# A masked attention with residual and layer norm: two attentions behind one score block, two items of other work behind the next

### What does this kernel compute?

```python
# x (8, 1024, 256) float32, adj (8, 1024, 1024) bool; 4 heads of 64
q, k, v = (split_heads(x @ W) for W in (Wq, Wk, Wv))
sim = jnp.einsum('bhid,bhjd->bhij', q, k) * 64 ** -0.5
sim = jnp.where(adj[:, None], sim, -jnp.finfo(sim.dtype).max)
attn = jax.nn.softmax(sim, axis=-1)
out = jnp.einsum('bhij,bhjd->bhid', attn, v)
out = merge_heads(out) @ Wo + bo
return layernorm(x + out)                   # over the last axis, eps 1e-5
```

### What was edited?

Attentions of two blocks are now done together behind the blocks with an even number, and the blocks with an odd number have no attention: the items, mostly two, stand directly behind the second maxima there. So the first item takes a bank that the block's first maxima used. The row sums and the normalisation ("norm") move to the blocks 2 and 6, among the attentions. A projection of the phase after next ("prj_early") takes the place of the first projection ("prj", 0). The transposition of the maxima goes behind the first value or projection item, or behind the output items. The last phase keeps single attentions at its end. The amount of arithmetic is the same. The hunks for GpSimd follow the same lists and are cut.

```diff
--- before.py
+++ after.py
@@ -29,45 +29,58 @@
 
 
 
-
+    end = last and pp == 1
     extra = {
-        0: {0: [("prj", 0)], 1: [("prj", 1)], 2: [("prj", 2), ("split", 0)], 3: [("v", 3)], 4: [("prj", 3)], 5: [("o", 0)],
-            6: [("o", 1), ("conv", 0)], 7: [("o", 2), ("split", 1)]},
-        1: {0: [("prj", 0)], 1: [("prj", 1), ("conv", 1)], 2: [("prj", 2)], 3: [("o", 3), ("dev", 0), ("conv", 2)],
-            4: [("prj", 3), ("dev", 1)], 5: [("v", 0), ("scale", 0)], 6: [("v", 1), ("scale", 2), ("scale", 4)],
-            7: [("v", 2), ("scale", 6), ("conv", 3)]},
+        0: {1: [("prj", 1), ("prj", 2)], 2: [("split", 0)], 3: [("v", 2), ("v", 3)], 5: [("o", 0), ("prj", 3)], 6: [("conv", 0)],
+            7: [("o", 1), ("prj_early", 0), ("split", 1)]},
+        1: {0: [("conv", 1)], 1: [("prj", 1), ("prj", 2)], 2: [("dev", 0)], 3: [("o", 2), ("o", 3)], 4: [("conv", 2)],
+            5: [("prj", 3), ("prj_early", 0), ("dev", 1), ("scale", 0)], 6: [("scale", 2), ("conv", 3)],
+            7: [("v", 0), ("v", 1), ("scale", 4), ("scale", 6)]},
     }[pp]
-    after = {0: {6: [("st", 0)]}, 1: {1: [("st", 1), ("st", 2)], 2: [("agg", 0)], 4: [("st", 3), ("agg", 1)]}}[pp]
+    after = {0: {6: [("st", 0)]}, 1: {0: [("st", 1)], 1: [("agg", 0)], 4: [("st", 2), ("st", 3)], 5: [("agg", 1)]}}[pp]
     if first:
 
-        extra = {0: [("prj", 0), ("conv", 3)], 1: [("prj", 1), ("split_w", 0)], 2: [("prj", 2)], 3: [("v", 3)],
-                 4: [("prj", 3), ("split", 0)], 6: [("conv", 0)], 7: [("split", 1)]}
+        extra = {0: [("conv", 3)], 1: [("prj", 0), ("prj", 1), ("prj", 2), ("split_w", 0)], 3: [("v", 3)], 5: [("prj", 3), ("split", 0)],
+                 6: [("conv", 0)], 7: [("prj_early", 0), ("split", 1)]}
         after = {}
-    if last and pp == 1:
-
-        extra = {0: [("o", 3)], 2: [("dev", 0), ("dev", 1)], 4: [("scale", 0), ("scale", 2)], 5: [("scale", 4), ("scale", 6)]}
-        after = {1: [("st", 1), ("st", 2)], 2: [("st", 3), ("agg", 0), ("agg", 1)]}
+    if end:
+
+        extra = {1: [("o", 2), ("o", 3)], 2: [("dev", 0)], 3: [("dev", 1)], 4: [("scale", 0), ("scale", 2)], 5: [("scale", 4), ("scale", 6)]}
+        after = {0: [("st", 1)], 1: [("agg", 0)], 2: [("st", 2), ("st", 3), ("agg", 1)]}
     blocks = []
     for n in range(8):
         order = [("mt", 0), ("max", (-1, 0)), ("max", (-1, 1))] if first and n == 0 else []
-        attention = [("att", n - 1)] if n else [("att_before", 7)]
-        if last and pp == 1 and n == 7:
+        if n == 0:
+            attention = [("att_before", 6), ("att_before", 7)]
+        elif end and n > 4:
+            attention = [("att", n - 1)]
+        else:
+            attention = [("att", n - 2), ("att", n - 1)] if n % 2 == 0 else []
+        if end and n == 7:
             order += [("s", (n, 0)), ("s", (n, 1)), ("norm_own", 0)] + attention
         else:
             order += [("max", (n, 0)), ("s", (n, 0)), ("s", (n, 1)), ("max", (n, 1))]
-            if n == 0 or n == (5 if pp else 4):
+            if n % 4 == row_sums_at(end):
                 order.append(("norm", n // 4))
             order += attention
-            if n % 4 == 3:
-                order.append(("mt", n // 4 + 1))
         if n % 4 == 0:
             order.append(("raw", 0 if n else 1))
         order += after.get(n, [])
-        if n % 4 == 1:
+        if n % 4 == row_sums_at(end):
             order.append(("l", 0 if n > 4 else 1))
-        order += extra.get(n, [])
+        items = extra.get(n, [])
+        if n % 4 == 3 and not (end and n == 7):
+
+            place = max(1, len([kind for kind, _ in items if kind == "o"])) if items else 0
+            items = items[:place] + [("mt", n // 4 + 1)] + items[place:]
+        order += items
         blocks.append(order)
     return blocks
+
+
+def row_sums_at(end):
+
+    return 1 if end else 2
 
 
 ORDERS = [phase_order(0), phase_order(1)]
@@ -97,7 +110,7 @@
 UNITS = ((0, 0), (1, 0), (1, 1), (0, 1))
 
 
-BANKS_OF = {"s": 2, "max": 2, "prj": 1, "mt": 1, "v": 1, "o": 1, "l": 1, "norm": 1, "norm_own": 1}
+BANKS_OF = {"s": 2, "max": 2, "prj": 1, "prj_early": 1, "mt": 1, "v": 1, "o": 1, "l": 1, "norm": 1, "norm_own": 1}
 
 
 class BankRing:
@@ -255,6 +268,8 @@
                 return S["mrow_done"], n_half(s, idx)
             if kind == "prj":
                 return S["prj_out"], n_prj(s + 1, idx)
+            if kind == "prj_early":
+                return S["prj_out"], n_prj(s + 2, idx)
             if kind == "v":
                 return S["v_ready"], n_four(b + 1 if pp else b, idx)
             if kind == "l":
@@ -268,6 +283,8 @@
         def present(kind, idx, pp, first, last):
             if kind == "prj":
                 return not last or pp == 0
+            if kind == "prj_early":
+                return not last
             if kind == "mt":
                 return not (last and pp == 1 and idx == 2)
             if kind == "max":
@@ -535,6 +552,8 @@
                             first_project(1, idx, banks[0])
                         elif kind == "prj":
                             project((s + 1) // 2, (pp + 1) % 2, idx, banks[0])
+                        elif kind == "prj_early":
+                            project(b + 1, pp, idx, banks[0])
                         elif kind == "v" and first and pp == 0:
                             first_values(idx, banks[0])
                         elif kind == "v":
@@ -891,9 +910,10 @@
                             exp(s, *idx, banks)
                         elif kind == "raw":
                             attention(s - idx, idx)
-                        elif kind == "prj":
-                            whole_part(s + 1, idx, banks[0])
-                            rounded_part(s + 1, idx)
+                        elif kind in ("prj", "prj_early"):
+                            target = s + 1 if kind == "prj" else s + 2
+                            whole_part(target, idx, banks[0])
+                            rounded_part(target, idx)
                         elif kind == "v":
                             values(b + pp, idx, banks[0])
                         elif kind == "l":
...
```

More of the change, by code:

```diff
@@ L1035, in body @@
                             deviation(b - 1, 0)
-                        if (pp, n) == (1, 3 if last else 5) and not first:
+                        if (pp, n) == (1, 4 if last else 6) and not first:
                             deviation(b - 1, 1)
@@ L1043, in body @@
                             sum_tile(s, n, 0)
-                        if n % 4 == 1 and s - f >= 0:
+                        if n % 4 == row_sums_at(last and pp == 1) and s - f >= 0:
                             ratio(n_half(s - f, f), queries)
@@ L1052, in body @@
                                 low_part(s + 1, idx)
+                            elif kind == "prj_early":
+                                low_part(s + 2, idx)
                             elif kind == "split":
@@ L1056, in body @@
                                 low_weights()
-                        if n % 4 == 2 and s - f >= 0:
+                        if n % 4 == row_sums_at(last and pp == 1) + 1 and s - f >= 0:
                             weigh(s - f, f)
```

### Where does the old version spend its time?

One profiled execution on the slowest core, in us unless ns is written; L12 is line 12 of the kernel. 1 busy time (PEld: TensorE's weight loads), 2 busy tenths in 40 slices (PEclk: granted clock), 3 DMA queues, 4 the chain that ended last, 5 costly groups with the idle time before them and its releaser, 6 DMA issues.

```text
span 844.8 us, 15279 instructions
## 1 busy us (share of the span) xinstructions
PE 825.4 (98%) x5134; PEld 462.7 (55%) x5134; DVE 748.5 (89%) x1845; ACT 583.9 (69%) x975; POOL 775.5 (92%) x497
## 2 busy tenths in 40 slices
PE   8899999999999999999999999999999999999986
PEld 4344565555655555655555555555565555655543
DVE  5789888899889999899889999889998899889966
ACT  5567767667866778758786678766787667865483
POOL 3399999999999999999999999999999999999694
PEclk9999999999999999999999999999999999999999
DMA  6021130010321005000050001401023000300022
GB/s 206 14 73 40 38 101 26 26 38 14 114 65 35 26 14 174 27 13 26 13 175 26 13 26 38 150 27 38 14 75 102 1 14 14 114 25 1 1 75 74
DMA packets 40556, 44.09 MB, mean 52 GB/s; under 512 B 1953, under 2 KB 36385, under 8 KB 40481
## 3 DMA queue, kind: packets, MB, share of 16 engines
q1 hardware_dynamic: 39936, 42.87, 15.9%
q10 hardware_dynamic: 544, 0.26, 0.1%
HBM read 34.73 MB, written 8.39 MB: 51 GB/s over the span
## 4 chain that ended last, share of the span: by engine, by line
PE 88%; DVE 6%; POOL 2%; ACT 2%; issue 1%; DMA 1%; SPq 0%; DVEq 0%; POOLq 0%; ACTq 0%
PE ot_ps L418 26%; PE ps L400 19%; PE ps L465 11%; PE ps L435 9%; PE ps L406 6%; PE ps L503 6%; PE ps L477 5%; PE ps L495 3%; DVE ps L631 3%; DVE ps L616 2%; PE ps L450 1%; PE ps L441 1%; POOL psums L1001 1%; PE ps L487 1%; DMA adj_u<-in_adj_dram 1%
## 5 line engine op out<-in xcount | busy, mean ns | idle before, releaser
L1001 POOL TENSOR_TENSOR psums<-psums,probs 128x1024 f32<-128x1024 f32 x188 | 448.6, 2386 | 17.9 <-ACT probs L785 6.5
L785 ACT ACTIVATE probs<-ps 128x512 f32<-128x512 f32 x512 | 290.4, 597 | 174.5 <-DVE ps L616 167.6
L631 DVE CUSTOM_DVE_ANT_0 ps<-ps,mask_n 128x512 f32<-128x512 f32 x512 | 342.8, 712 | 58.8 <-PE ps L435 54.3
L616 DVE SCALAR_TENSOR_TENSOR ps<-mask_t,ps 128x512 f32<-128x512 uint8 x512 | 321.9, 696 | 6.1 <-PE ps L406 6.1
L418 PE MATMUL ot_ps<-probs,v_sb 128*64 128x512 f32 x1024 | 247.9, 605 | 0.0
L400 PE MATMUL ps<-staged 64*128 64x512 f32 x1536 | 221.0, 392 | 3.8 <-ACT probs L785 3.0
L400 PEld LDWEIGHTS ps<-staged 64*128 64x128 f32 x1536 | 144.9, 185 | 35.7 <-ACT probs L785 6.4
L418 PEld LDWEIGHTS ot_ps<-probs,v_sb 128*64 128x64 f32 x1024 | 62.2, 136 | 118.3 <-issue 118.2
L435 PE MATMUL ps<-staged 64*128 64x512 f32 x512 | 114.2, 444 | 3.4 <-DVE mx L631 2.2
L406 PE MATMUL ps<-mrow,sel 64*128 64x512 f32 x512 | 102.0, 392 | 0.4 <-DVE mrow L646 0.4
L986 POOL TENSOR_TENSOR staged<-plain,staged 128x512 fp32r<-128x512 f32 x64 | 81.9, 1280 | 10.4 <-ACT plain L831 9.6
(11 more groups left out here) (96 smaller groups left out, 812.6 us busy)
## 6 DMA issues: line engine op xcount, KB each, us to landing
adj_u<-in_adj_dram SPq DMA_DIRECT2D x32, 256.0 KB, 4.3
mask_t<-in_adjt_dram SPq DMA_DIRECT2D x32, 256.0 KB, 4.5
y<-in_x_dram SPq DMA_DIRECT2D x16, 512.0 KB, 4.0
xt_sb<-in_xt_dram SPq DMA_DIRECT2D x15, 512.0 KB, 3.5
out_dram<-y SPq DMA_DIRECT2D x14, 512.0 KB, 3.8
out_dram<-y SPq DMA_DIRECT2D x4, 256.0 KB, 2.3
xt_sb<-in_xt_dram SPq DMA_DIRECT2D x2, 256.0 KB, 3.4
wv<-in_wv_dram SPq DMA_DIRECT2D x1, 256.0 KB, 7.0
```

Source lines behind the costliest of these rows:

```text
L616: nc.vector.scalar_tensor_tensor(out=banks[h][:], in0=mask_t[:, j, f * HALF:(f + 1) * HALF], scalar=-1.0, in1=banks[h][:], op0=ALU.add, op ...
L631: nc.vector.tensor_tensor_reduce(out=banks[h][:], in0=banks[h][:], in1=mask_n[:, i, a * HALF:(a + 1) * HALF], scale=1.0, scalar=-3.0e38, o ...
L785: nc.scalar.activation(probs[n % RING][:, h, a], banks[h][:], ACT.Exp, scale=SCALE * BIG).then_inc(S["p_ready"], 1)
L1001: nc.gpsimd.tensor_tensor(out=psums[:, :, f], in0=psums[:, :, f], in1=both[:, :, a], op=ALU.add).then_inc(S["sum_done"], 1)
```

### How fast was the old version?

| | before |
|---|---|
| median of 3 runs | 846.16 us (845.04 to 846.34) |
| profiled execution: own time, span | 846.64 us, 844.8 us |
| TensorE (PE) matmuls busy | 825.4 us, 98% |
| GpSimd (POOL) busy | 775.5 us, 92% |
| VectorE (DVE) busy | 748.5 us, 89% |
| ScalarE (ACT) busy | 583.9 us, 69% |
| share of PE in the chain that ended last | 88% |
| granted TensorE clock | 0.996 |

### Faster or slower?

Run time stayed within half a per cent, up by 0.25%.

The changed kernel takes 847.81 us in the median of 9 runs (846.55 to 849.95), the kernel before 846.32 us (845.04 to 846.60). The ratio is 1.0025 with a 95% interval of 1.0013 to 1.0037: a quarter of a per cent slower, where 831 us was forecast. The profiled execution is the fastest of the nine (846.55 us, span 844.7 us).

A forecast was written before the change was run, and what follows sets the result against it. The prediction took TensorE to bound the kernel, with GpSimd almost without slack: 846 us, less 19 for saved passages between matmul forms, plus 4 for waits, gives 831 us, with 825 to 841 us for 8 in 10.

The forecast's parts named there:

- The passages: On TensorE: each change from one matmul form to another costs some 0.19 us; 99 fewer save 19 us.
- GpSimd's need: In steady phases: GpSimd is busy 98.91 of 102 us, TensorE would then need 99.5; almost no slack left.
- The waits of the new order: Two projections in one block hand GpSimd, ScalarE and the bank ring work in bursts; such waits cost some 4 us.
- The first and the last batch: At the kernel's start and end: the first batch saves 15 passages and the last 6, at 0.19 us each.
- the bank of the first item: In odd blocks: VectorE frees it with 0.39 us of slack, enough unless VectorE runs later.
- The strongest way to the other side: In 64 odd blocks: first item waits 0.6 us for later VectorE; 39 us outweigh 19, giving 866 us; slower: chance 0.08.

### Why was the prediction wrong?

The forecast was 831 us (825 to 841) and faster; the kernel takes 847.81 us, 1.0025 (1.0013 to 1.0037) of the time before.

**The main cause.** The change saves about 2.3 us of passages between matmul forms in each steady batch of 101.3 us, and two things take it away, each alone sufficient. First, in block 7 of the second phase the second item takes the bank of the block's first score tile, which waits for an exponential that ScalarE does late, behind row sums, a scaling and a mask conversion of 1.90 us that the change itself put ahead of it: TensorE loses 1.64 us a batch. This alone makes the steady batch of the changed kernel 101.03 us. Second, GpSimd's queue has no slack to let TensorE go faster, so that it holds the kernel when the first hindrance is gone. With the conversion moved behind the exponentials of that block the kernel took 845.74 us, 1.0006 (0.9997 to 1.0016) of the kernel before as timed beside it; with GpSimd relieved of nearly all of its bias additions 848.45 us, 1.0038 (1.0025 to 1.0052); with both 837.76 us, 0.9909 (0.9894 to 0.9924). The same relief in the kernel before gave 845.38 us, 1.0001 (0.9991 to 1.0011), which is nothing.

**The passages (99 of them at 0.19 us, 19 us): right in size where the batch is steady.** The passages of a steady batch fall from 48 to 35, as counted. With both hindrances away it takes 99.39 us instead of 101.31. With the two small waits that remain (0.18 and 0.24 us) taken off as well, 13 passages are worth 2.34 us, 0.18 us each. The Trainium skill (TensorEngine Tiling (Array Packing), Key Properties) says that a change of tiling mode drains TensorE. The traces agree in so far as such a change costs about 0.1 us at the end of the group before and 0.1 at the start of the next; that a drain is what costs it they do not show.

**GpSimd's need: the step that failed, first part.** The forecast saw 98.91 busy us in 102, set that against the 99.5 us that TensorE would need, and found almost no slack but still enough. Busy time isn't what a queue needs. Between 200 and 700 us of the kernel before GpSimd waits for others only this long:

```profile
POOL sums L956 <- ACT rsum L809: 3.1, 5, 0.6
```

That is 0.62 us in a batch of 101.32; the rest is work and the short spaces between some 63 instructions, so GpSimd alone needs about 100.7 us. It was nearly full before, and by this reading the most that any order could have gained over many batches, while it kept this work, was some 0.6 us a batch. With the conversion moved the six steady batches averaged 100.89 us, 0.43 less than before. The Trainium skill (Perfetto Trace Analysis, Identifying the Most-Contended Engine) takes GpSimd's occupancy for a fair measure of how close it is to its limit. The trace agrees only to within some 3%: with the conversion moved, in a batch of 103.11 us in which TensorE stood for GpSimd, GpSimd was 99.95 us busy, 97%, and had no more to give. With the conversion moved, TensorE ran two batches in 99.4 us while GpSimd fell behind, and then stood up to 2.16 us at a time for its low parts of the tokens.

**The waits of the new order (4 us in the sum): the step that failed, second part.** The forecast tested the bank of the first item against VectorE, and that held: the reduction ended 0.5 us before the item. For the bursts that it saw coming to ScalarE and the banks it put 4 us without a row to size them. It did not test the second item's bank, whose release is ScalarE's, nor read what ScalarE has to do between the exponentials of block 6 and those of block 7. Over the steady part 6 x 1.64 = 9.8 us went there, and 6 x 0.42 = 2.5 us to the two small waits: 12.3 us in place of 4, of the 14 us that the passages saved there. With the transposition and the values item exchanged the wait moved to the values item and grew to 2.34 us, and the kernel took 857.38 us: the place is what waits, whoever stands in it.

**The first and the last batch (15 and 6 passages, 4 us): saved nothing.** The first batch ended 0.2 us later than before and the last took 1.1 us longer. In the traces the first batch falls from 56 passages to 44, 12 and not 15, as the projections and values of its first phase run in the form of the attention; the last falls by 6. The first has no output projections yet, so that block 3 of its second phase holds only the transposition, and TensorE meets two waits there without cover, 1.33 and 0.80 us, with a granted clock of 0.66 in the 5 us behind them. With a projection moved there the second batch began at 122.13 instead of 124.08 us. In the last phase TensorE stands 2.33 us behind the transposition of block 3; that this is what the last batch loses was not tried.

**The strongest way to the other side** was told as waits of the first items for VectorE in 64 odd blocks, at 866 us. It did not happen: between 200 and 700 us the profile of the changed kernel names no wait of TensorE for VectorE, and VectorE's slack before the first item was 0.5 us where 0.39 had been read before.

The runs of the changed kernel spread over 3.4 us, those of the kernel before over 1.6. The clock goes with it: the three slowest of the nine (849.36 to 849.95 us) had a mean granted clock of 0.990, the other six (846.55 to 848.26) 0.994. A fall of the clock behind a wait, shown below, costs 1.5 us at one place; that such falls are all of the spread is not shown. The trace of the changed kernel is of its fastest execution, which took as long as the traced one of the kernel before (846.55 and 846.64 us), so these lines do not place the 1.5 us by which the medians differ.

### What carries over to other kernels?

When one engine is the limit and a second is over 90% busy, read the second one's waits, not its busy share: if next to nothing releases it late, it is full, and saving on the first engine ends where the second begins. When items are moved to another place in a ring of buffers, find for each item which result its buffer held and which engine frees it, and read that engine's queue up to that point. When removing one wait brings less than it cost, remove the suspected second limit together with it and alone, with the unchanged kernel as control.

### What did the runs show of the hardware?

The granted clock can fall after a wait of about 2 us, and doesn't always, even at one place of the program. In the last phase TensorE stands 2.33 us in the changed kernel, and 2.34 us with the conversion moved and GpSimd relieved. The timeline of PE, first of the changed kernel:

```profile
802.20 0.49 PE L458 MATMUL ps<-ident,m 128*128 128x128 f32 x2
805.02 0.96 PE L417 MATMUL ps<-staged 64*128 64x512 f32 x6 [2.33 <-ACT probs L804]
805.78 0.43 PE L423 MATMUL ps<-mrow,sel 64*128 64x512 f32 x2
```

Then of the other:

```profile
792.29 0.49 PE L458 MATMUL ps<-ident,m 128*128 128x128 f32 x2
795.12 1.65 PE L417 MATMUL ps<-staged 64*128 64x512 f32 x6 [2.34 <-ACT probs L804]
796.53 0.67 PE L423 MATMUL ps<-mrow,sel 64*128 64x512 f32 x2
```

And its busy times behind the wait, where the third value from the right is the granted clock:

```profile
794.90:800.00 5.10, 4.88 (x22) 3.25 (x24) 2.56 (x5) 2.08 (x6) 4.62 (x7) 0.67 0.00 0
```

The six products behind the wait take 1.41 us to the next group instead of 0.76, since part of the stretch is at 1.2 instead of 2.4 GHz. Waits for GpSimd cost more than their length in the same way: with the conversion moved, after one of 1.91 us that ended at 386.06, the granted clock was 0.66 between 386 and 391 us. Within one execution, of the kernel with the conversion moved and block 3 of the first batch filled, a wait of 1.78 us at 384.44 was followed by 0.66 over 5 us, and waits of 2.01 us at 587.65 and 1.79 us at 689.11, for the same GpSimd work in later batches, by 1.00.
